# Fusing the last two head groups of a gated cross-attention kernel into one stage, and spreading the softmax sums with one product

## The edit

The last two groups form one stage: 13 slots for probabilities in place of a ring of 4 (in buffers that are free by then), a buffer of its own for the last `Wo`, other banks for group 7, and the scores of group 7 are ordered ahead of most of the value products of group 6. The sums go through one fp32 product of a 128x128 matrix of ones with the 512 column sums, which leaves each sum in all partitions; VectorE then takes the reciprocal of all 512 columns, and the spread by transposes and ScalarE's copy go. The orders of all engines in the other stages and at the beginning are written anew. The diff is cut; the new orders of the even and odd stages are shown on VectorE only around the reciprocal.

```diff
+    def slot(i, at):
+        return [sb(f"pT_hi{i}", [P, QW], F32R, at=at), sb(f"pT_lo{i}", [P, QW], F32R)]
+
+    SLOT = 2 * QW * 4
+    pT += [slot(P_SLOTS + i, wq_at + i * SLOT) for i in range(4)]
+    pT += [slot(P_SLOTS + 4 + i, ctx_at + i * SLOT) for i in range(KT - P_SLOTS - 4)]
+    wo7, wo7_raw = split_buffer("last_wo", [P, GQ, DM])
+    WbT = sb("WbT", [P, DC, DM])
     RAT = sb("RAT", [P, DC, EXPERTS + ER])
...
+    def pv_bank(g):
+        return bank(6 if g < KVH - 1 else 5)
+
+    def sum_bank(g):
+        return bank(7 if g < KVH - 1 else 4)
+
+    def u_bank(g):
+        return bank(7 if g < KVH - 1 else 6)
+
+    def p_slot(g, kt):
+        return pT[kt % P_SLOTS if g < KVH - 2 else kt]
+
...
             for i in range(CTX_PARTS[c]):
                 load_ctx(c, i)
-                if (c, i) == (0, 1):
-                    sp.dma_start(xin[:, :], x).then_inc(x_ld, 16)
             if c == 0:
                 sp.dma_start(biases[:, :], biases_d).then_inc(bias_ld, 16)
                 sp.dma_start(wv_raw[:, :, :], Wv[0]).then_inc(wv_ld, 16)
+                sp.dma_start(xin[:, :], x).then_inc(x_ld, 16)
             elif c == 1:
                 sp.dma_start(wq_raw[:, :, :], Wq[0]).then_inc(wq_ld, 16)
...
+                sp.dma_start(wo7_raw[:, :, :], Wo[KVH - 1]).then_inc(last_wo_ld, 16)
                 sp.dma_start(WbT[:, :, :], WbT_d).then_inc(ffn_ld, 16)
                 sp.dma_start(RAT[:, :, :], RAT_d).then_inc(ffn_ld, 16)
                 sp.dma_start(BT[:, :], BT_d).then_inc(ffn_ld, 16)
+                sp.wait_ge(s_mm, KT * KVH)
                 sp.dma_start(bb[:, :], b_base.partition_broadcast(P)).then_inc(bb_ld, 16)
-            if g + 1 < KVH:
+            if g + 2 < KVH:
                 sp.wait_ge(o_mm, g + 1)
                 sp.dma_start(wo_raw[:, :, :], Wo[g + 1]).then_inc(wo_ld, 16)
...
 
         clear_score_tail()
         split_wk(0)
-        x_rstds()
         split_wv(0)
         scaled_bias()
-        split_wk(1)
+        x_rstds()
         for i in range(0, 2):
             split_wq(1, i)
...
             else:
-                for i in range(0, 2):
-                    split_wo(g, i)
-                for kt in range(0, 12):
+                p_lo(g, 0)
+                split_wo(g, 0)
+                p_lo(g, 1)
+                split_wo(g, 1)
+                for kt in range(2, 13):
                     p_lo(g, kt)
+                split_wq(g + 2, 0)
                 split_wk(g + 2)
-                p_lo(g, 12)
-                for i in range(0, 2):
-                    split_wq(g + 2, i)
+                split_wq(g + 2, 1)
+
+        g = KVH - 2
+        for kt in range(0, 3):
+            p_lo(g, kt)
+        split_wo(g, 0)
+        for kt in range(3, 6):
+            p_lo(g, kt)
+        split_wo(g, 1)
+        for kt in range(6, 13):
+            p_lo(g, kt)
+        split_wo(g + 1, 0)
+        for kt in range(0, 13):
+            p_lo(g + 1, kt)
+        split_wo(g + 1, 1)
 
...
-        def inverse_rows(g):
-            act.wait_ge(rb_mm, g + 1)
-            need(act, on_s, g)
-            act.activation(rrow[:, :], bank(B_R), ACT.Copy).then_inc(rc_s, 1)
+            act.activation(oT[0][:, :], pv_bank(g), ACT.Identity, bias=bv[:, g:g + 1]).then_inc(o_hi_s, 1)
...
             act.wait_ge(ex_s, len(STEPS) * g + step_of(kt) + 1)
-            need(act, pv_mm, KT * g + max(0, kt - P_SLOTS + 1))
-            act.activation(pT[kt % P_SLOTS][0][0:n, :], sT[0:n, kt, :], ACT.Copy).then_inc(p_hi_s, 1)
+            if g < KVH - 2:
+                need(act, pv_mm, KT * g + max(0, kt - P_SLOTS + 1))
+            elif g == KVH - 1:
+                act.wait_ge(pv_mm, KT * (KVH - 2) + kt + 1)
+            elif kt < P_SLOTS:
+                act.wait_ge(pv_mm, KT * g)
+            elif kt < P_SLOTS + 4:
+                act.wait_ge(q_mm, KVH)
+            else:
+                act.wait_ge(k_mm, NCH * KVH)
+                act.wait_ge(v_mm, VU * KVH // 2)
+            act.activation(p_slot(g, kt)[0][0:n, :], sT[0:n, kt, :], ACT.Copy).then_inc(p_hi_s, 1)
...
+        g = KVH - 2
+        k_hi(g + 1, 0)
+        for b in range(0, 2):
+            exp(g, b)
+        for kt in range(0, 2):
+            p_hi(g, kt)
+        exp(g, 2)
+        k_hi(g + 1, 1)
+        p_hi(g, 2)
+        q_copy(g + 1)
+        k_hi(g + 1, 2)
+        exp(g, 3)
+        p_hi(g, 3)
+        exp(g, 4)
+        k_hi(g + 1, 3)
+        p_hi(g, 4)
+        q_hi(g + 1)
+        p_hi(g, 5)
+        exp(g, 5)
+        v_hi((g + 1) // 2, 4)
+        evict(g + 1, 0)
+        p_hi(g, 6)
+        for kt in range(1, 3):
+            evict(g + 1, kt)
+        for b in range(6, 8):
+            exp(g, b)
+        evict(g + 1, 3)
+        for kt in range(7, 10):
+            p_hi(g, kt)
+        for kt in range(4, 7):
+            evict(g + 1, kt)
+        for kt in range(10, 12):
+            p_hi(g, kt)
+        for kt in range(7, 10):
+            evict(g + 1, kt)
+        p_hi(g, 12)
+        for kt in range(10, 13):
+            evict(g + 1, kt)
+        for u in range(5, 7):
+            v_hi((g + 1) // 2, u)
+        exp(g + 1, 0)
+        p_hi(g + 1, 0)
+        exp(g + 1, 1)
+        p_hi(g + 1, 1)
+        exp(g + 1, 2)
+        for kt in range(2, 4):
+            p_hi(g + 1, kt)
+        exp(g + 1, 3)
+        for kt in range(4, 6):
+            p_hi(g + 1, kt)
+        exp(g + 1, 4)
+        for kt in range(6, 8):
+            p_hi(g + 1, kt)
+        o_hi(g)
+        exp(g + 1, 5)
+        for kt in range(8, 10):
+            p_hi(g + 1, kt)
+        exp(g + 1, 6)
+        for kt in range(10, 12):
+            p_hi(g + 1, kt)
+        exp(g + 1, 7)
+        p_hi(g + 1, 12)
+        o_hi(g + 1)
...
             if kt == 0:
-                need(dve, o_add, g)
-                dve.tensor_copy(bank(B_SUM), sT[:, 0, :]).then_inc(sm_s, 1)
+                if g < KVH - 1:
+                    need(dve, o_add, g)
+                else:
+                    dve.wait_ge(v_split, VU * KVH // 2)
+                dve.tensor_copy(sum_bank(g), sT[:, 0, :]).then_inc(sm_s, 1)
                 return
             dve.wait_ge(sm_s, KT * g + kt)
-            dve.tensor_tensor(bank(B_SUM) if kt < KT - 1 else csum[:, :], bank(B_SUM), sT[:, kt, :], ALU.add)\
+            if kt == KT - 1:
+                need(dve, rs_mm, g)
+            dve.tensor_tensor(sum_bank(g) if kt < KT - 1 else csum[:, :], sum_bank(g), sT[:, kt, :], ALU.add)\
                .then_inc(sm_s, 1)
 
         def row_inverse(g):
             dve.wait_ge(rs_mm, g + 1)
-            need(dve, rb_mm, g)
-            dve.reciprocal(rinv[:, :], bank(B_RS, GQ)).then_inc(ri_s, 1)
+            need(dve, on_s, g)
+            dve.reciprocal(rrow[:, :], sum_bank(g)).then_inc(ri_s, 1)
 
         def normalise(g):
             dve.wait_ge(pv_mm, KT * (g + 1))
-            dve.wait_ge(rc_s, g + 1)
-            dve.tensor_tensor(bank(B_PV), bank(B_PV), rrow[:, :], ALU.mult).then_inc(on_s, 1)
+            dve.wait_ge(ri_s, g + 1)
+            dve.tensor_tensor(pv_bank(g), pv_bank(g), rrow[:, :], ALU.mult).then_inc(on_s, 1)
...
-        for i in range(0, 2):
+        for i in range(0, 4):
             ctx_lo(*CTX_UNITS[i])
         x_stats()
-        ctx_lo(*CTX_UNITS[2])
         x_mean_var()
         x_var_eps()
-        ctx_lo(*CTX_UNITS[3])
         x_normalised()
...
+                for u in range(5, 7):
+                    v_lo((g + 1) // 2, u)
                 for kt in range(5, 7):
                     running_max(g + 1, kt)
                 row_inverse(g)
+                normalise(g)
                 running_max(g + 1, 7)
-                normalise(g)
                 o_lo(g)
                 for kt in range(8, 13):
                     running_max(g + 1, kt)
                 accumulate(g)
...
+                for kt in range(6, 8):
                     running_max(g + 1, kt)
                 row_inverse(g)
+                for kt in range(8, 10):
+                    running_max(g + 1, kt)
                 normalise(g)
-                running_max(g + 1, 7)
                 o_lo(g)
-                for kt in range(8, 11):
+                v_lo((g + 1) // 2, 2)
+                for kt in range(10, 13):
                     running_max(g + 1, kt)
                 v_lo((g + 1) // 2, 3)
-                for kt in range(11, 13):
-                    running_max(g + 1, kt)
                 accumulate(g)
...
+        g = KVH - 2
+        row_max(g)
+        subtract_max(g, 0)
+        k_lo(g + 1, 0)
+        for b in range(1, 3):
+            subtract_max(g, b)
+        running_sum(g, 0)
+        subtract_max(g, 3)
+        running_sum(g, 1)
+        k_lo(g + 1, 1)
+        running_sum(g, 2)
+        subtract_max(g, 4)
+        k_lo(g + 1, 2)
+        subtract_max(g, 5)
+        running_sum(g, 3)
+        q_bias(g + 1)
+        running_sum(g, 4)
+        k_lo(g + 1, 3)
+        running_sum(g, 5)
+        q_lo(g + 1)
+        running_sum(g, 6)
+        subtract_max(g, 6)
```

(309 more changed lines are left out.)

268 lines of the change are left out of this document (90 added, 178 removed).

## What the kernel has to compute

```python
x = x + tanh(g_xattn) * attention(layernorm(x), ctx)   # 32 heads of 128, 8 key/value heads, 1601 keys, out @ Wo + bo
x = x + tanh(g_ffn) * ffn(layernorm(x))                # W_base plus a top-2 router over 8 experts of rank 16
```

## The kernel as it stood

| what | before |
|---|---|
| time, median of 3 runs (range) | 422.54 us (421.22 to 422.89) |
| the profiled execution: time, and span of its slowest core | 420.78 us, 419.2 us |
| TensorE busy | 378.2 us (90%) |
| VectorE busy | 279.3 us (67%) |
| GpSimd busy | 269.4 us (64%) |
| ScalarE busy | 227.5 us (54%) |
| TensorE waits for `p_lo`, in all and the longest | 9.9 us, 7.7 us |
| TensorE waits for the first split of the context | 9.0 us in two waits |

### Its profile

How to read it: one execution, slowest core, us unless ns; L and a number is a source line. 1 busy time by engine, 2 the same in 40 slices (tenths; PEclk the granted TensorE clock), 3 DMA queues, 4 the chain that set the end, 5 groups by cost and what they waited for, 6 DMA issues and landing times.

```text
span 419.2 us, 7187 instructions; the slowest of 8 cores (417.3 to 419.2 us)
## 1 busy us (share of the span) xinstructions
PE 378.2 (90%) x2043; PEld 324.4 (77%) x2043; DVE 279.3 (67%) x419; ACT 227.5 (54%) x384; POOL 269.4 (64%) x207
## 2 busy tenths in 40 slices
PE   2799999999999999999999999999999999917656
PEld 1699589879898798879987898789897998615433
DVE  1564758965883669957884579748865689587332
ACT  2363728843873348734964279627934478347300
POOL 3500775898877377899767378897775768069510
PEclk9999999999999999999999999999999999966968
DMA  7933021105100220123000501051001104120000
GB/s 182 312 148 104 23 102 27 50 2 202 25 2 2 101 102 25 51 88 117 25 2 0 202 25 40 13 181 46 2 1 42 59 3 144 45 90 1 1 0 27
DMA packets 7719, 27.38 MB, mean 65 GB/s; under 512 B 1152, under 2 KB 3200, under 8 KB 5504
## 3 DMA queue, kind: packets, MB, share of 16 engines
q1 hardware_dynamic: 7680, 26.92, 19.4%
HBM read 26.65 MB, written 0.26 MB: 64 GB/s over the span
## 4 chain that ended last, share of the span: by engine, by line
PE 78%; POOL 5%; issue 4%; DVE 4%; DMA 4%; ACT 3%; SPq 0%; DVEq 0%; ACTq 0%; POOLq 0%
PE psum L939 25%; PE psum L941 24%; PE psum L940 24%; PE psum L983 3%; DMA ctx_raw<-in_ctxT 2%; PE psum L1061 1%; DVE oT_lo L700 1%; DVE psum L696 1%; ACT oT_hi L445 1%; DMA wo_raw<-in_Wo 1%; POOL wq_lo L316 1%; POOL pT_lo L337 1%; DMA wk_raw<-in_Wk 1%; ACT pT_hi L461 1%; POOL wo_lo L316 1%
## 5 line engine op out<-in xcount | busy, mean ns | idle before, releaser
L337 POOL TENSOR_TENSOR pT_lo<-scoresT,pT_hi 128x512 fp32r<-128x512 f32 (+1 forms) x104 | 132.8, 1298 | 47.0 <-ACT pT_hi L461 47.0
L440 ACT ACTIVATE scoresT<-psum 128x512 f32<-128x512 f32 (+1 forms) x104 | 59.7, 594 | 41.5 <-PE psum L941 40.0
L662 DVE TENSOR_TENSOR running_max<-psum,running_max 128x512 f32<-128x512 f32 (+1 forms) x88 | 60.5, 687 | 27.3 <-ACT scoresT L440 23.5
L674 DVE TENSOR_TENSOR scoresT<-scoresT,psum 128x1024 f32<-128x1024 f32 (+1 forms) x64 | 63.1, 1013 | 7.2 <-PE psum L983 7.2
L685 DVE TENSOR_TENSOR psum<-psum,scoresT 128x512 f32<-128x512 f32 x88 | 61.2, 695 | 6.2 <-ACT scoresT L455 1.9
L461 ACT ACTIVATE pT_hi<-scoresT 128x512 fp32r<-128x512 f32 (+1 forms) x104 | 62.1, 624 | 5.6 <-PE psum L941 3.2
L455 ACT ACTIVATE scoresT<-scoresT 128x1024 f32<-128x1024 f32 (+1 forms) x64 | 57.1, 892 | 10.0 <-DVE scoresT L674 10.0
L939 PE MATMUL psum<-wv_hi,ctx_lo 128*128 128x256 f32 (+1 forms) x208 | 59.5, 286 | 1.1 <-POOL wv_lo L316 1.1
L940 PE MATMUL psum<-wv_lo,ctx_hi 128*128 128x256 f32 (+1 forms) x208 | 59.1, 284 | 0.0
L941 PE MATMUL psum<-wv_hi,ctx_hi 128*128 128x256 f32 (+1 forms) x208 | 59.0, 284 | 0.0
L939 PE MATMUL psum<-ctx_hi,wk_lo 128*128 128x402 f32 (+1 forms) x128 | 46.5, 363 | 9.0 <-DVE ctx_lo L622 9.0
(11 more groups left out here) (123 smaller groups left out, 732.2 us busy)
## 6 DMA issues: line engine op xcount, KB each, us to landing
wq_raw<-in_Wq SPq DMA_DIRECT2D x8, 1024.0 KB, 5.5
wo_raw<-in_Wo SPq DMA_DIRECT2D x8, 1024.0 KB, 5.1
wk_raw<-in_Wk SPq DMA_DIRECT2D x8, 256.0 KB, 2.6
wv_raw<-in_Wv SPq DMA_DIRECT2D x4, 512.0 KB, 3.6
ctx_raw<-in_ctxT SPq DMA_DIRECT2D x4, 402.0 KB, 11.3
WbT<-in_WbT SPq DMA_DIRECT2D x1, 1024.0 KB, 6.3
ctx_raw<-in_ctxT SPq DMA_DIRECT2D x4, 201.0 KB, 6.1
ctx_raw<-in_ctxT SPq DMA_DIRECT2D x2, 395.0 KB, 13.8
```

The lines of the kernel that those rows point to most:

```text
L337: pool.tensor_tensor(pT[kt % P_SLOTS][1][0:n, :], sT[0:n, kt, :], f32(pT[kt % P_SLOTS][0][0:n, :]), ALU.subtract).then_inc(p_lo_s, 1)
L440: act.activation(sT[0:n, kt, :], bank(kt % S_RING)[0:n, :], ACT.Copy).then_inc(s_ev, 1)
L662: dve.tensor_tensor(rmax[0:n, :], bank(kt % S_RING)[0:n, :], so_far, ALU.max).then_inc(mx_s, 1)
L674: dve.tensor_tensor(part, part, bank(B_M)[0:n, :].unsqueeze(1) .to_broadcast([n, len(STEPS[b]), QW]), ALU.subtract).then_inc(sub_s, 1)
```

## On the chip

The kernel now needs 3.2% less time.

The changed kernel takes 409.14 us (median of 4 runs) against 422.72 us: a ratio of 0.9681, with a 95% interval from 0.9640 to 0.9722. The profiled execution took 408.09 us, its slowest core 406.6 us.

A forecast was written before the change was run, and what follows sets the result against it. The prediction took TensorE to bound the middle of the kernel but not its end. It summed 422.5 - 13 (earlier low parts) + 2 (exposed last reciprocal) to about 411 us, between 403 and 418.

The forecast's parts named there:

- the last scores end early enough for the low parts of group 7's probabilities to run from 362 to 378 us: Last stage: last scores end near 355 us, so GpSimd's low parts run from 362 to 378 us, 13 us earlier.
- the late load of the last weights and the missing overlap together cost the end: End of the kernel: weights loaded only after the projection before (5.04 us), and the last softmax with nothing beside it.
- a reciprocal of 512 columns takes 3.4 us: VectorE, each group's inverse: 6.3 ns a column, 3.4 us for 512 columns, an estimate.
- this reciprocal stands ahead of the last softmax (3.4 us) and costs 2 us net at the very end: Last stage, VectorE: the preceding group's reciprocal delays the last softmax; the last one is exposed, about 2 us net.
- the reciprocal costs nothing in the other stages, where VectorE has 11 us of slack: Stages before the last: VectorE's slack of 11 us takes the reciprocal, TensorE loses four transposes; counted as zero.
- the reordered beginning brings nothing: Beginning of the kernel: the new order there was counted as zero.
- 11 had been forecast for the end: Last stage and end: low parts 13 us earlier, less about 2 us for the exposed reciprocal.
- The way to a slower kernel that the prediction named: Six stages: reciprocal delays the running maxima some 2.5 us each, last stage gains little; about 426 us, chance of slower 0.07.

## Looking back

### Why the prediction was right, and where it was not

The main cause of the gain is the fused last stage. Before, TensorE worked 14.52 of the 27 us after group 6, because group 7's softmax ran with nothing beside it; the change runs ten value tiles of group 6 there, and its projection later. With the fused stage alone, and everything else as before, the kernel took 410.0 us instead of 422.2.

- The forecast that the last scores end early enough for the low parts of group 7's probabilities to run from 362 to 378 us: they ran from 360.97 to 377.88 us. The step held, though its parts were off: the last scores ended at 351.7 us and not near 355, and from there to the first low part it took 9.3 us and not 7.4. One number under it was misread too: the low parts of the kernel before ran from 377.43 to 393.6 us, and not from 375 to 391.2, since the one in the chain that ends at 391.2 us wasn't the last of them.
- That the late load of the last weights and the missing overlap together cost the end: the prediction didn't say how much each was. With the weights loaded early and nothing else changed the kernel took 419.94 us, 2.3 us less; the overlap is the larger part.
- That a reciprocal of 512 columns takes 3.4 us, estimated from 183 ns for 4 columns and 164 ns for 1: it took 3.35 us.
- That this reciprocal stands ahead of the last softmax (3.4 us) and costs 2 us net at the very end: with the inverse of before in all groups the way from group 7's maxima to the last projection fell from 31.1 to 26.5 us, 2.6 us of it ahead of the softmax's low parts and 2.0 behind them. That is 4.6 us against 5.4.
- That the reciprocal costs nothing in the other stages, where VectorE has 11 us of slack, and that the reordered beginning brings nothing: this is the step that failed, twice, in opposite directions. First, the slack is an average. The scores of the next group pass through three PSUM banks, each of which is free again only when VectorE has taken its maximum, and in the stages 0, 2 and 4 the reciprocal stands just ahead of a maximum that TensorE needs: on VectorE (changed kernel, slowest core)

```profile
82.08 3.35 DVE L789 RECIPROCAL inverse_rows<-psum 128x512 f32<-128x512 f32 x1
85.53 0.70 DVE L794 TENSOR_TENSOR psum<-psum,inverse_rows 128x512 f32<-128x512 f32 x1
86.14 0.68 DVE L755 TENSOR_TENSOR running_max<-psum,running_max 128x512 f32<-128x512 f32 x1
```

and on TensorE (the bracket is idle us before it and what ended it)

```profile
86.97 0.47 PE L1082 MATMUL psum<-q_hi,k_lo 128*128 128x512 f32 x1 [1.45 <-DVE running_max L755]
```

The maximum behind the reciprocal and the normalising ends at 86.8 us, and TensorE had waited 1.45 us for it. The even stages have three such waits, together 4.5 us on that core. With the old inverse in groups 0 to 5 alone the kernel took 405.13 us, so there the reciprocal cost 3.3 us, not zero. The waits alone are about half of that. From the transposes of group 0's maxima to those of group 6's, on core 2 of the changed kernel:

```profile
51.43 0.60 PE L1126 MATMUL psum<-ident,running_max 128*128 128x128 f32 x4
...
318.07 0.60 PE L1126 MATMUL psum<-ident,running_max 128*128 128x128 f32 x4
```

and on the slowest core of the kernel with the old inverse in groups 0 to 5:

```profile
51.83 0.60 PE L1140 MATMUL psum<-ident,running_max 128*128 128x128 f32 x4
...
316.76 0.60 PE L1140 MATMUL psum<-ident,running_max 128*128 128x128 f32 x4
```

That is 266.6 us against 264.9, 1.7 us more: each even stage is about 1.0 us longer, and each odd one, where no such wait stands, 0.5 us shorter without the four transposes. On core 5, the slowest, the same way took 269.6 us, because its granted clock fell behind two of the three waits (the last section shows one).

Second, the new orders of the other stages and of the beginning are not neutral: two kernels with the fused stage and the old inverse, one with the old orders and one with the new, took 410.0 and 400.4 us, so the orders gave 9.6 us. In the mean of the eight cores their traces put 2.1 us of it ahead of the transposes of group 0's maxima, which is the beginning, and 5.9 us between these and those of group 6's; 2.0 us of the latter is the wait at the start of the fused stage that the old orders cause.

So the last stage came out nearly as forecast, and largely for the reasons given: from the transposes of group 6's maxima to the last projection the change saved 10.5 us, and 11 had been forecast for the end. That the whole time was met as well, 411 us against 409.14, is luck: outside that stage the gain of the orders and the cost of the reciprocals, both put at nothing, largely cancel: in the two traces they leave 2.1 of the 12.6 us. The measured sum, from 422.2: -12.2 for the fused stage, -9.6 for the orders, +8.0 for the reciprocals (3.3 in groups 0 to 5, 4.7 in the last two), 408.4 us in all. The forecast had everything in the last stage: -16.4 for the fused order, +3.4 and +2 for the reciprocals, and nothing elsewhere. For the fused order the marks of the run with it alone give 15.1 us (59.4 from group 6's maxima to the last projection, where the kernel before has 71.7 and 2.8 of a query product ahead of them); that run's time gained less because of the 2.0 us wait. The way to a slower kernel that the prediction named, the reciprocal holding up the maxima, was real, but cost 3.3 us in those stages where it had been priced at 15 us (2.5 us in each of six), and the new orders more than paid for it. The second half of the change, the one product with ones and the reciprocal of 512 columns, is a loss: without it the same kernel takes 400.4 us.

### What to carry to other kernels

When the last of several pipelined groups runs alone, its latency is paid in full; ordering its scores ahead of the remaining work of the group before it was worth 3% here (410.0 us against 422.2). A long operation on an engine with slack still costs what it delays: look at what stands right behind it in the engine's order and who waits for that, and divide first (128x4, 183 ns) and spread afterwards where the spread (here four transposes, 0.45 us, and a copy, 0.61 us) costs less than the division of all columns (3.35 us). A wait named in the chain says what came last, and removing it gains only down to the next one: the load of the last weights stood in the chain with 5.04 us, and with the load early the kernel gained 2.3.

### What the runs showed of the hardware

A short wait of TensorE can cost more than itself. Here is the changed kernel, in the stretch of the wait at 86.97 us, on two of its cores (the first line of each names the columns; x counts instructions):

```profile
core 5: us, PE busy (x) PEld busy (x) DVE busy (x) ACT busy (x) POOL busy (x), PEclk, DMA share, GB/s
86.00:88.00 2.00, 0.94 (x3) 0.48 (x3) 1.70 (x4) 1.66 (x3) 1.85 (x2) 1.00 0.00 0
88.00:92.00 4.00, 3.88 (x10) 2.82 (x11) 2.08 (x4) 1.20 (x2) 3.85 (x3) 0.57 0.00 0
...
core 2: us, PE busy (x) PEld busy (x) DVE busy (x) ACT busy (x) POOL busy (x), PEclk, DMA share, GB/s
86.00:88.00 2.00, 0.86 (x3) 0.48 (x3) 1.71 (x4) 1.50 (x3) 1.85 (x2) 1.00 0.00 0
88.00:92.00 4.00, 3.79 (x17) 2.91 (x17) 3.02 (x6) 1.95 (x4) 3.85 (x3) 1.00 0.00 0
```

Both cores had about the same wait of 1.5 us. On core 5 the granted clock of the next 4 us was 0.57, near the lower of the two levels (1.2 of 2.4 GHz), and TensorE got through 10 matmuls instead of 17; on core 2 it stayed at 1.00. From the first transposes of group 0's maxima to those of group 1 core 5 took 42.66 us and core 2 41.21 us. From 55 to 315 us the changed kernel has a mean clock of 0.99 on three cores and 1.00 on five; with the old inverse in groups 0 to 5, where no wait for a maximum is longer than 0.4 us, it is 1.00 on all eight. Why one core's clock fell and the other's did not, these runs don't show.

In the chains of waits the fp32 product of the ones with 512 columns takes 0.87 us (two records of 592 ns), and the four fp32 products with a single column that it replaces take 0.79 us: here the 512 columns were hardly dearer than 4 for TensorE.
